# Four buffers of their own for the last two groups' rows of x, and the second expert block turned in the tail

**Profiler page.** How to read it: one execution, slowest core, us unless ns; L and a number is a source line. 1 busy time by engine, 2 the same in 40 slices (tenths; PEclk the granted TensorE clock), 3 DMA queues, 4 the chain that set the end, 5 groups by cost and what they waited for, 6 DMA issues and landing times. The chain is left out here.

```text
span 773.0 us, 19252 instructions
## 1 busy us (share of the span) xinstructions
PE 703.4 (91%) x5548; PEld 684.8 (89%) x5549; DVE 513.9 (66%) x1273; ACT 448.4 (58%) x1048; POOL 428.8 (55%) x389
## 2 busy tenths in 40 slices
PE   4997979999999376699999999999999999999992
PEld 3887879898899375699999999999999999999992
DVE  5678699999988888555565555655555556555550
ACT  4997877677766122255555555555555555555550
POOL 5147766658677771035465555455554656554554
PEclk9999889999999789899999999999999999999997
DMA  6244546445545357667777787677876867778743
GB/s 190 84 130 152 157 126 214 159 140 169 179 140 168 122 174 226 208 164 179 166 168 169 187 178 175 159 170 169 185 177 160 185 164 168 177 175 180 177 84 41
DMA packets 74577, 125.51 MB, mean 162 GB/s; under 512 B 8994, under 2 KB 32548, under 8 KB 74532
## 3 DMA queue, kind: packets, MB, share of 16 engines
q1 hardware_dynamic: 46132, 85.69, 35.8%
q0 software_dynamic: 27168, 37.70, 26.0%
q10 hardware_dynamic: 1232, 1.57, 0.6%
HBM read 78.86 MB, written 46.07 MB: 162 GB/s over the span
## 5 line engine op out<-in xcount | busy, mean ns | idle before, releaser
L571 POOL DMA_INDIRECT out<-ys,token_u x142 | 234.5, 1652 | 241.6 <-DMA out<-ys,token_u 91.3
L1156 PE MATMUL ps_y<-w2s,hts 128*128 x1704 | 220.9, 286 | 0.0
L1156 PE MATMUL ps_h<-xgs,w1b 128*128 128x256 f32 x1704 | 213.4, 281 | 2.8 <-DVE xgs L1065 2.8
L1156 PEld LDWEIGHTS ps_h<-xgs,w1b 128*128 128x128 f32 x1704 | 207.0, 190 | 3.1 <-DVE xgs L1065 3.1
L1156 PEld LDWEIGHTS ps_y<-w2s,hts 128*128 128x128 f32 x1704 | 208.3, 191 | 0.0
L1070 DVE TENSOR_TENSOR w1b<-w1raw,w1b 128x512 fp32r<-128x512 f32 x142 | 97.5, 687 | 123.4 <-ACT w1b L705 123.4
L538 POOL DMA_INDIRECT rows_by_expert<-xa,slot_u x124 | 135.8, 1095 | 60.7 <-issue 34.0
L716 ACT ACTIVATE ys<-ps_y,factor 128x256 f32<-128x256 f32 x142 | 59.6, 470 | 131.5 <-PE ps_y L1156 131.5
L1156 PE MATMUL ps_kq<-wkq,xns 128*128 128x264 f32 (+1 forms) x768 | 117.9, 305 | 9.5 <-ACT logits L617 6.0
L1156 PEld LDWEIGHTS ps_kq<-wkq,xns 128*128 128x128 f32 x768 | 104.9, 196 | 15.1 <-issue 8.1
L1129 DVE SCALAR_TENSOR_TENSOR hts<-ps_h,hts 128x512 fp32r<-128x512 f32 x142 | 97.1, 684 | 4.5 <-ACT hts L710 4.5
(11 more groups left out here) (156 smaller groups left out, 748.6 us busy)
## 6 DMA issues: line engine op xcount, KB each, us to landing
w1raw<-in_L_ffn_W SPq DMA_DIRECT2D x71, 512.0 KB, 3.8
xg<-rows_by_expert SPq DMA_DIRECT2D x71, 266.0 KB, 3.3
xr<-in_L_attn_x SPq DMA_DIRECT2D x32, 256.0 KB, 3.4
out<-xr SPq DMA_DIRECT2D x32, 256.0 KB
xt<-in_L_attn_x SPq DMA_DIRECT2D x15, 512.0 KB, 4.2
wraw<-in_L_ffn_W SPq DMA_DIRECT2D x14, 256.0 KB, 2.8
out<-ys,token_u POOLq DMA_INDIRECT x142, 4.5
rows_by_expert<-xa,slot_u POOLq DMA_INDIRECT x124
```

Source lines behind the costliest of these rows:

```text
L571: pool.indirect_dma_start(out_tokens, bass.IndirectOffsetOnAxis(ap=token_u[:, k, s:s + 1], axis=0), ys[:, k, s], None, compute_op=ALU.add) ...
L1156: ins = nc.tensor.matmul(out, stationary(s_), moving(m_), start=first and i == 0, stop=last and i == len(PASSES) - 1)
```

**Starting point.**

- median of 3 runs: 772.06 us (771.47 to 772.24)
- profiled execution, its own time: 774.68 us
- its span: 773.0 us
- TensorE busy: 703.4 us (91%)
- VectorE busy: 513.9 us (66%)
- ScalarE busy: 448.4 us (58%)
- GpSimd busy: 428.8 us (55%)
- mean granted TensorE clock: 0.971

**Reference program.**

```python
xn = layernorm(x)
q, k = elu(xn @ Wq.T + bq) + 1, elu(xn @ Wk.T + bk) + 1
v = xn @ Wv.T + bv
kv = einsum('bthd,bthe->bhde', k, v)                 # over the whole sequence
attn = (q @ kv) / clip(q . sum_t k, 1e-6) @ Wo.T + bo
gates = top2(softmax(xn @ Wg)), normalized
ffn = sum over the two chosen experts of gate * relu(xn @ W1[e]) @ W2[e]
out = x + attn + ffn
```

**Modification.** The last four half groups (groups 14 and 15) have buffers of their own, `xr_late`, with semaphores of their own, and are loaded together with W1 and the rows of the first two blocks. This point, with its waits for the end of the first stage, stands in slot 76 instead of 82, ahead of that slot's store and ring load. The second block's rows are turned in slot 92 and split in slot 94, and no longer in the first step of the blocks.

```diff
+LATE = 4
+        xr_late = sb(f, "xr_late", [P, LATE, 2, C])
+        late_in = [sem(f"late_in{k}") for k in range(LATE)]
-        FIRST_LOADS, FIRST_TURN = LAST_GROUP + LAST[WEIGH], LAST_GROUP + LAST[REST] + 1
+        FIRST_LOADS, FIRST_TURN = LAST_GROUP, LAST_GROUP + LAST[REST] + 1
+        RINGED = 2 * GROUPS - LATE
+        def pair_rows(j):
+            return xr[:, j % XR] if j < RINGED else xr_late[:, j - RINGED]
...
+            def load_late(k):
+                g, pair = divmod(RINGED + k, 2)
+                sp.dma_start(xr_late[:, k], x_rows[g][:, 2 * pair:2 * pair + 2]).then_inc(late_in[k], 16)
             def store_out(g, pair):
-                sp.dma_start(out_rows[g][:, 2 * pair:2 * pair + 2], xr[:, j % XR]).then_inc(out_stored[j % XR], 16)
+                sp.dma_start(out_rows[g][:, 2 * pair:2 * pair + 2], pair_rows(j)).then_inc(out_stored[j % XR], 16)
...
                 if at == FIRST_LOADS:
                     a_ended(sp)
                     sp.wait_ge(table_ready, 4)
-                    step(0, range(2))
+                    for k in range(2):
+                        load_late(2 * k)
+                        load_late(2 * k + 1)
+                        step(0, [k])
...
                 g = attention(at, ADD, -5)
-                if g is not None:
+                if g is not None and 2 * g < RINGED:
                     load_xr(g, 0)
                 g = attention(at, ADD, -2)
-                if g is not None:
+                if g is not None and 2 * g < RINGED:
                     load_xr(g, 1)
...
             leading_xg(0, 0)
+            leading_xg(1, 1)
...
+                    if more and not first:
                         leading_xg(b + 1, (k + 1) % STEP)
...
             def add_attention(g, pair):
-                dve.wait_ge(xr_in[j % XR], 16 * (j // XR + 1))
+                if j < RINGED:
+                    dve.wait_ge(xr_in[j % XR], 16 * (j // XR + 1))
+                else:
+                    dve.wait_ge(late_in[j - RINGED], 16)
                 dve.wait_ge(o_ready, j + 1)
-                part = xr[:, j % XR]
+                part = pair_rows(j)
...
+                if at == FIRST_TURN + 4:
+                    rest_of_xg(1, 1)
...
+                    if more and not first:
                         rest_of_xg(b + 1, (k + 1) % STEP)
...
-                if at == FIRST_TURN:
-                    turn_gathered(0, 0, 0)
+                if at in (FIRST_TURN, FIRST_TURN + 2):
+                    turn_gathered((at - FIRST_TURN) // 2, (at - FIRST_TURN) // 2, 0)
...
-                    if not (last and k == count - 1):
+                    if earlier and not (last and k == count - 1):
                         turn_gathered(b + 1, (k + 1) % STEP, p + (k + 1) // STEP)
```

More of the change, by code:

```diff
@@ L1137, in step @@
                     b = STEP * p + k
-                    more = not (last and k == count - 1)
+                    more, first = not (last and k == count - 1), isinstance(p, int) and b == 0
                     if more:
```

**Outcome.** The edit hardly moved the run time (+0.41%).

| | before | changed |
|---|---|---|
| median, timed side by side, 14 runs each | 773.93 us | 776.71 us |
| lowest to highest | 771.47 to 777.6 us | 774.1 to 780.3 us |
| profiled execution, its own time | 774.68 us | 778.82 us |
| its span | 773.0 us | 777.1 us |
| mean granted TensorE clock | 0.971 | 0.961 |

The changed kernel takes 1.0041 times as long, 95% interval 1.0027 to 1.0054: about 3.2 us more (the medians of the table lie 2.8 us apart). The prediction had been 775 us against 772.06 us, 2.9 us more.

The account below looks back on a forecast made before the run. Bound by the attention's last groups (vector engine, TensorE and ring of three buffers taking turns), with gapless expert blocks behind. Terms 9 - 1.4 - 4.5, about +3 us on 772.06 us, gave 775 us, range 770.5 to 780.5.

Parts of the forecast that it names:

- The other suspect: Rival theory of the follow-up experiments: the new buffers' 1 MB and the turning in the tail cost the time; no chance given.
- The wait's end and the stall at group 11: SyncE in slot 76: last send lands at 295 to 296 us, group 11's second half at 306 to 307, stall 11 us.
- The prediction's one term of 10.6 us: SyncE's queue ahead of group 11's second load: eight transfers, 2.58 MB at 243 GB/s, take 10.6 us.
- How late group 13 comes: Ring of three buffers: group 13's second half lands at about 320 to 321 us instead of 311.73, 9 us late.
- The half clock at group 14, 1.4 us: Matmuls behind group 13's second half: 2.67 us at half clock become about 1.6; gain 1.4 us with the bias matmul.
- The second block's early turn, 4.5 us: Second block's first layer: wait of 2.84 us for turned rows and 1.65 us of slow matmuls go, gain about 4.5 us.
- The sum: Whole hand-over from attention to expert blocks: 9 - 1.4 - 4.5, about +3 us; slower by over 0.2% had chance 0.63.
- The prediction's way to a faster kernel: Group 11's load lands by 303 us, ring catches up, some 3 us delay against 5.9 gained: about 769 us; faster 0.17.

**Why the prediction was right.**

**The main cause.** SyncE issues the tail's loads, stores and the first blocks' loads in one order, and the change puts its wait for the end of the first stage ahead of a load that the attention needs sooner. SyncE waits 8.7 us there; the load of group 11's second half goes out at 300.93 us, where the kernel before issued it at 288.98 us, and the vector engine, and TensorE with it, stand still for 12.56 us. Moving this wait alone in the kernel before made it 0.70% slower (interval 0.53 to 0.86%), and the changed kernel with wait and transfers put back took as long as the kernel before (0.9998, interval 0.9982 to 1.0015). With the transfers left there and the wait alone moved ahead again it was 0.37% slower (interval 0.18 to 0.56%). The other suspect has a smaller part: the four buffers alone, with all in the old place and without the early turn, made the kernel 0.24% slower (0.10 to 0.38%), and the early turn in the kernel before changed nothing measurable (0.9991, 0.9967 to 1.0016).

**The wait's end and the stall at group 11: right.** The prediction had the last send land at 295 to 296 us, eight transfers of 2.58 MB behind it take 10.6 us, and the load land at 306 to 307 us, for a stall of 11 us. The wait ended at 293.77 us in an execution that was 1.2 us ahead at that point, so at 295 us on the prediction's scale; the add ran at 306.67 us, and the stall was 12.56 us. The prediction's one term of 10.6 us was in fact two: SyncE needed 7.2 us to issue the eight transfers and a store, and the load then took 5.7 us to land, where the tail's ring loads in the kernel before took 2.7 to 3.7 us. The Trainium skill (DMA: Bandwidth & Descriptors, section Anatomy of one DMA — SWDGE (gpsimd) path) says that DMA engines do not wait on semaphores, the issuing sequencer does before dispatch; the section is about transfers that GpSimd issues, and the trace shows the same of SyncE's: the 8.7 us stand as a wait of SyncE's queue, and its next transfer goes out at 293.77 us.

**How late group 13 comes: about right.** Predicted were 9 us. From group 10's first add to group 13's second the kernel before takes 26.83 us and the changed one 35.05 us, 8.2 us more. A good part of the stall replaced an old one: the vector engine's idle time before group 13 went from 5.36 to 0.94 us. Of the 8.2 us, 4.8 come with the wait's new place (34.36 us with the wait alone in slot 76, 29.59 us with both in slot 82), 0.7 with that of the transfers, and 2.8 are there even with both in the old slot, as a ring load then waits for a store that stands behind four more transfers.

**The half clock at group 14, 1.4 us: the clock came, the time did not.** The prediction took 1.4 us off because the matmuls behind group 13's second add would run at the full clock. They did, at 2.4 GHz, 1.58 us, where they had run mostly at the lower level of 1.2 GHz, 2.67 us. But from that add to the first layer both kernels take the same, 7.65 and 7.66 us. In the kernel before TensorE has no gap from 312.57 us to the first layer, so these matmuls were on its path. In the changed kernel something else takes their place: TensorE starts them 0.3 us later behind the add, turns the second block's rows among them (0.60 us), and waits 0.48 us for the vector engine. That engine's next add starts 3.0 us after group 13's in both kernels, as it has two splits of the queries and two of W1 to do first, 1.28 us for each pair. Without the early turn the changed kernel takes 7.39 us there. With wait and transfers in the old slot and the clock halved again (2.76 us), the same two kernels take 8.31 us each, 0.65 and 0.92 us more. So the full clock is worth something, and how much of the 1.4 us is not shown; the term of the sum came out at nothing.

**The second block's early turn, 4.5 us: mis-sized and put down to the wrong part.** The prediction read the wait of 2.84 us, which the profile puts down to the turned rows, and the 1.65 us of half clock behind it as what the turn is worth. From the first block's first layer to the third block's the changed kernel wins 2.9 us (14.03 to 11.15 us). The early turn alone wins 1.2 us there (12.85 us), 0.8 us when the stretch before is counted too, and leaves a wait of 2.13 us, which is ended by the split of W1 and not by the rows; behind it the clock is still halved (4.61 us for 24 matmuls). The four buffers alone win 3.0 us (11.05 us), 2.3 us with the stretch before. In the kernel before the vector engine's last add waited 2.38 us for a ring load and held up everything behind it on that engine, the split of W1 as well as that of the rows:

```profile
321.08 0.69 DVE L930 TENSOR_TENSOR xr<-ps_kq,xr 128x512 f32<-128x512 f32 x1 [2.38 <-DMA xr<-in_L_attn_x]
...
324.30 0.68 DVE L1070 TENSOR_TENSOR w1b<-w1raw,w1b 128x512 fp32r<-128x512 f32 x1
324.90 0.69 DVE L1065 TENSOR_TENSOR xgs<-ps_x,xgs 128x512 fp32r<-128x512 f32 x1
```

The changed kernel without the turn takes 11.05 us too: in it the turn wins nothing. Its gain is met by a new wait of 1.61 us for the third block's rows, whose load SyncE issues at 329.72 us, behind the tail's last store. With wait and transfers in the old slot that wait is 0.58 us, and there the turn does win, 0.9 us over both stretches (18.47 against 19.36 us).

**The sum.** In the profiled executions the terms are +8.2, 0 and -2.9 us, +5.3 us, where the prediction had +9, -1.4 and -4.5, +3 us. The direction and its cause were foretold; that the timed difference of about 3.2 us lies so close to the 3 us is partly luck, since the two gains together were put 3 us too high and the trace of the changed kernel shows 5.3 us. The profiled execution was 1.2 us ahead before the hand-over, and single runs of the changed kernel lie between 774.1 and 780.3 us; what the unprofiled runs do otherwise isn't seen. The prediction's way to a faster kernel, a load that lands by 303 us, did not happen: it landed at 306.6 us, although 330 GB/s were moved between 300 and 305 us.

**What to carry to other kernels.**

Where one engine issues the transfers of two stages in program order, a wait for the second stage stops the first stage's loads as well. So before a block of prefetches is moved up, look when its waits are met and which load comes next in that queue: here the wait was met at 293.8 us, and the vector engine wanted the rows of a load that stood behind it at 294.1 us.

A gap is put down to the wait that ended last, and often a second one ends just before it. Before pricing what the removal of the first is worth, follow the waiting engine's own order back: the vector engine's last add stood ahead of both of the operands that the second block needed.

**What was not expected of the hardware.**

A store's buffer came free later when four more transfers stood ahead of it in the same queue. The load that reuses the buffer was issued 4.5 us after the two stores in the kernel before (303.54 to 308.00 us), and 6.0 and 6.7 us after them with four more loads of 256 KB ahead (305.37 to 311.38 us, 308.54 to 315.24 us). The tendency is clearer than the size: with the early turn alone, and no transfer more than in the kernel before, it was 5.5 us (302.74 to 308.25 us). So putting the transfers later didn't take their cost away: with the wait alone in slot 76 the vector engine idled 3.39 us at group 11 and 9.40 us at group 13, 12.79 us in sum, against 12.56 and 0.94 us with the transfers in slot 76 too.
